# Fourth selection and placing one token step later, two late tiles inside the last step

## The diff under test

- `choose(3)` and `rank(3)` move from step 13 to step 14, `place(3)` from step 13 to the end of step 14.
- In step 14, ScalarE rounds the transposed probabilities (`high_p`) ahead of the exponentials of tile 15, instead of behind them.
- Late tiles 0 and 1 are transposed, rounded, multiplied and copied inside step 15, ahead of attention 15 on TensorE, in the two banks of `scores_ps`; the late tiles behind the loop are 2 to 11.
- GpSimd: `norm_factors(3)` goes ahead of the step's multiplication in step 5; `put_tile(7)` goes ahead of it in step 13 and `put_tile(8)` behind it; `put_tile(9)` goes to step 15, and tiles 10 to 15 are put behind the last second norm (before: 12 to 15).

```diff
--- before.py
+++ after.py
@@ -213,9 +213,13 @@
         part_ps, ctiles_ps, tiles_ps, end_ps = [route[:, c:c + E] for c in (112, 120, 128, 136)]
         last_ps = xT_ps[:, 256:256 + T * E]
         cmp_ps = route[:, 160:160 + Q * E].rearrange("p (j e) -> p j e", e=E)
-        lhT_ps = [pT_ps[z % 2] if z < NB else bank[2 + (z - NB) % 2] for z in range(T)]
+        EARLY = 2
+        early_ps = [scores_ps[:, 512 * z:512 * z + 512] for z in range(EARLY)]
+        lhT_ps = [early_ps[z] if z < EARLY else pT_ps[z % 2] if z < NB else bank[2 + (z - NB) % 2] for z in range(T)]
         sum_ps = [bank[4], scores_ps[:, 0:512], scores_ps[:, 512:1024], bank[5]]
-        late_ps = [[att_ps, scores_ps[:, 0:512], scores_ps[:, 512:1024]][z % 3] if z < NB else sum_ps[z - NB] for z in range(T)]
+        late_ps = [early_ps[z][:, D:2 * D] if z < EARLY else
+                   ([att_ps, scores_ps[:, 0:512], scores_ps[:, 512:1024]][z % 3] if z < NB else sum_ps[z - NB])[:, 0:D]
+                   for z in range(T)]
         diag = [late_hid[:, n, 0:P] for n in range(2 * (T - NB))]
 
         gT_ps = [bank[3], bank[2]]
@@ -635,13 +639,12 @@
                 w, m = t - 1, t + 1
                 if inside(w):
                     second_norm(w)
-                if 6 <= t < T - 3:
+                if t == 5:
+                    norm_factors(3)
+                if 6 <= t < T - 2:
                     put_tile(t - 6)
-                if t == T - 2:
-                    put_tile(8, [1])
                 if t == T - 1:
-                    put_tile(10)
-                    put_tile(11)
+                    put_tile(9)
                 if inside(m):
 
                     pool.wait_ge(inv_done, m + 1)
@@ -650,8 +653,6 @@
                                             ALU.mult).then_inc(norm_done, 1)
                 if t == 0:
                     shared_low()
-                if t == 5:
-                    norm_factors(3)
                 if t - 2 in BY_POOL:
                     hidden(t - 2)
                 if 1 <= t < 1 + E // 2:
@@ -668,14 +669,11 @@
                     nc.gpsimd.tensor_tensor(Wd_lo[:, part, :], raw_d[n][:, z, :, :],
                                             Wd_hi[:, part, :].bitcast(F32), ALU.subtract).then_inc(wd_lo_done, 1)
                 if t == T - 3:
-                    put_tile(7)
-                    put_tile(8, [0])
-                if t == T - 2:
-                    put_tile(9)
+                    put_tile(8)
 
             token_loop(step, between, first=-3)
             second_norm(T - 1)
-            for t in range(BATCHES[4][0], T):
+            for t in range(10, T):
                 put_tile(t)
             pool.wait_ge(tile_row_done, 1)
             for n in (2, 3):
@@ -832,9 +830,16 @@
                 nc.scalar.activation(lhT[z % 2][:, :, :], lhT_ps[z][0:FH, 0:2 * P].rearrange("p (k s) -> p k s", k=2),
                                      ACT.Copy).then_inc(lhT_done, 1)
 
+            def late_copy(z):
+                act.wait_ge(late_done, z + 1)
+                nc.scalar.activation(late_out[:, z, :], late_ps[z], ACT.Copy).then_inc(late_read, 1)
+
             def step(t, q):
                 u, v, m, w, n = t + 2, t - 2, t + 1, t - 1, t + 3
-                if t == 1:
+                if t == T - 2:
+                    high_p(t)
+                    exponentials(m)
+                elif t == 1:
                     high_x(u)
                     exponentials(m)
                 else:
@@ -842,7 +847,11 @@
                         exponentials(m)
                     if inside(u):
                         high_x(u)
-                high_p(t)
+                if t != T - 2:
+                    high_p(t)
+                if t == T - 1:
+                    late_hidden(0)
+                    late_hidden(1)
                 if inside(n):
                     norm_x(n)
                 if inside(v):
@@ -852,6 +861,9 @@
                     if t == T - 1:
                         round_down(3)
                     high_xn2(w, 1 - q)
+                if t == T - 1:
+                    late_copy(0)
+                    late_copy(1)
                 if 1 <= t < 1 + E // 2:
                     for e in (2 * t - 2, 2 * t - 1):
 
@@ -862,18 +874,14 @@
 
             token_loop(step)
 
-            def late_copy(z):
-                act.wait_ge(late_done, z + 1)
-                nc.scalar.activation(late_out[:, z, :], late_ps[z][:, 0:D], ACT.Copy).then_inc(late_read, 1)
-
             gates_of_shared(T - 2)
             second_norm(T - 1)
-            late_hidden(0)
+            late_hidden(2)
             high_xn2(T - 1, (T - 1) % 2)
-            late_hidden(1)
-            late_copy(0)
+            late_hidden(3)
+            late_copy(2)
             gates_of_shared(T - 1)
-            for z in range(2, NB):
+            for z in range(4, NB):
                 late_hidden(z)
                 if z < NB - 1:
                     late_copy(z - 1)
@@ -923,7 +931,7 @@
                 store(act, c)
             for z in range(NB, T):
                 act.wait_ge(tail_summed, z - NB + 1)
-                nc.scalar.activation(x_sb[:, z, :], late_ps[z][:, 0:D], ACT.Copy).then_inc(tail_copied, 1)
+                nc.scalar.activation(x_sb[:, z, :], late_ps[z], ACT.Copy).then_inc(tail_copied, 1)
                 if z % 2:
                     act.wait_ge(tail_copied, z - NB + 1)
                     store(act, z // 2)
@@ -1168,10 +1176,10 @@
                     sum_rows(m)
                 if 1 <= t < 4:
                     norm_stats(range(9 + 2 * t, min(11 + 2 * t, T)))
-                if t == T - 3:
-                    choose(3)
                 if inside(v) and v not in BY_POOL:
                     hidden(v)
+                if t == T - 2:
+                    choose(3)
                 if inside(u):
                     max_rows(u)
                 if inside(w) and t < T - 2:
@@ -1179,14 +1187,14 @@
                 if inside(u):
                     subtract(u)
                 for b, (_, z) in enumerate(BATCHES):
-                    if t == (z + 1 if b == 3 else z + 2) and b >= MOVED:
-                        place(b)
                     if z + 1 == t and b > 3:
                         choose(b)
                 if inside(t):
                     second_norm(t)
                 if t >= T - 2:
                     low_xn2(w, 1 - q)
+                if t == T - 2:
+                    place(3)
 
             dve.wait_ge(const_route, 10)
             dve.wait_ge(ld_misc, 64)
@@ -1433,13 +1441,13 @@
 
             def late_down(z):
                 pe.wait_ge(lhT_done, z + 1)
-                after(pe, late_read, min(z, NB) - 2)
+                after(pe, late_read, 2 if z == 2 else min(z, NB) - 2)
                 for k in range(2):
-                    mm = nc.tensor.matmul(late_ps[z][:, 0:D], lhT[z % 2][:, k, :], Wds[:, k, :], start=(k == 0), stop=(k == 1 and z < NB))
+                    mm = nc.tensor.matmul(late_ps[z], lhT[z % 2][:, k, :], Wds[:, k, :], start=(k == 0), stop=(k == 1 and z < NB))
                 mm.then_inc(late_done, 1)
 
             def tail_sum(z, weights, rows, last=False):
-                mm = nc.tensor.matmul(late_ps[z][:, 0:D], weights, rows, start=False, stop=last)
+                mm = nc.tensor.matmul(late_ps[z], weights, rows, start=False, stop=last)
                 if last:
                     mm.then_inc(tail_summed, 1)
 
@@ -1525,14 +1533,20 @@
                 for b, (_, z) in enumerate(BATCHES):
                     if z + 2 == t and b != 3:
                         rank(b)
+                if t == T - 1:
+                    pe.wait_ge(sub_done, T)
+                    late_transpose(0)
+                    late_transpose(1)
+                    late_down(0)
+                    late_down(1)
                 if inside(w) and t < T - 2:
                     transpose_xn2(w)
                 if inside(t):
                     attention(t)
-                if t == T - 3:
-                    rank(3)
                 if t >= T - 2:
                     transpose_xn2(w)
+                if t == T - 2:
+                    rank(3)
 
             pe.wait_ge(A_done, 4)
             transpose_x(0)
@@ -1554,21 +1568,21 @@
             rank(4)
             shared_up(T - 2, T % 2)
             pe.wait_ge(pT_lo_done, 2 * T)
-            late_transpose(0)
-            late_transpose(1)
+            late_transpose(2)
+            late_transpose(3)
             transpose_xn2(T - 1)
             pe.wait_ge(x2_done, T)
-            late_down(0)
+            late_down(2)
             rank(5)
             shared_up(T - 1, (T - 1) % 2)
-            late_transpose(2)
-            late_down(1)
-            late_transpose(3)
+            late_transpose(4)
+            late_down(3)
+            late_transpose(5)
             rank(6)
             nc.tensor.matmul(last_ps, ones_r[:, :], mask[:, :, :].rearrange("p t e -> p (t e)"), start=True, stop=True)
```

(4 more changed lines are left out.)

## The program it belongs to

```python
def reference(x, ctx, g_xattn, g_ffn, ...):      # x (2,1024,256), ctx (2,64,256)
    x = x + tanh(g_xattn) * xattn(layernorm(x), ctx)   # 16 heads of 64, softmax over 64 keys
    h = layernorm(x)                                   # (2048, 256)
    scores = sigmoid(h @ W_router)                     # 8 experts
    _, sel = top_k(scores + expert_bias, 2)
    w = take_along_axis(scores, sel, 1);  w = w / (w.sum(-1) + 1e-20)
    shared = silu(h @ Wg_s) * (h @ Wu_s) @ Wd_s        # F = 192
    routed = sum over the two chosen e of  w_e * (silu(h @ Wg[e]) * (h @ Wu[e]) @ Wd[e])
    return x + tanh(g_ffn) * (shared + routed)
```

## Baseline

| what | value |
|---|---|
| median of 3 runs | 307.86 us (304.25 to 309.23) |
| the profiled execution: time / span | 305.99 us / 304.2 us |
| busy share of the span: PE, DVE, ACT, POOL | 91%, 79%, 53%, 57% |
| fourth selection `choose(3)` on DVE | 157.29 to 160.01 us |
| its placing, `place(3)`, on DVE | 163.17 to 163.90 us |
| attention of tile 13 on PE ends, of tile 14, of tile 15 | 160.7, 171.2, 176.9 us |
| statistics of the last second norm done (DVE) | 178.42 us |
| last late tile's products end on PE | 196.2 us |

### Profiler output for the unedited kernel

One profiled execution on the slowest core, in us unless ns is written; L12 is line 12 of the kernel. 1 busy time (PEld: TensorE's weight loads), 2 busy tenths in 40 slices (PEclk: granted clock), 3 DMA queues, 4 the chain that ended last, 5 costly groups with the idle time before them and its releaser, 6 DMA issues.

```text
span 304.2 us, 6562 instructions
## 1 busy us (share of the span) xinstructions
PE 277.8 (91%) x1746; PEld 249.2 (82%) x1747; DVE 239.6 (79%) x691; ACT 159.8 (53%) x414; POOL 172.9 (57%) x234
## 2 busy tenths in 40 slices
PE   2899989999999899999996978988799999999994
PEld 1788768898897798999886966877699899999983
DVE  0489989999999789989989477379877776777694
ACT  1453475666766555573553243654355555556631
POOL 8012226787758876887855877638635344444440
PEclk9999999999999999999998699999999999999999
DMA  6999994133359999913121123322334343435797
GB/s 191 365 285 326 267 298 129 42 98 104 103 170 306 307 304 321 269 45 106 35 70 56 53 78 106 100 55 73 101 110 120 108 111 111 126 113 166 260 316 239
DMA packets 45007, 49.74 MB, mean 164 GB/s; under 512 B 3929, under 2 KB 41651, under 8 KB 44979
## 3 DMA queue, kind: packets, MB, share of 16 engines
q1 hardware_dynamic: 39938, 39.37, 45.0%
q0 software_dynamic: 3408, 8.46, 8.2%
q10 hardware_dynamic: 1632, 1.57, 1.5%
HBM read 21.67 MB, written 28.64 MB: 165 GB/s over the span
## 4 chain that ended last, share of the span: by engine, by line
PE 54%; DVE 26%; issue 7%; ACT 5%; POOL 3%; DMA 3%; SPq 1%; DVEq 0%; ACTq 0%; POOLq 0%
PE bank L1401 6%; PE bank L1403 5%; PE bank L1402 5%; PE scores_ps L1401 4%; PE scores_ps L1403 4%; PE scores_ps L1402 4%; DVE pT_lo L1129 4%; DVE probs L1152 4%; DVE row_sum L1136 3%; PE bank L1347 3%; DVE row_max L1146 3%; DMA Wk_sb<-in_L_xattn_Wk_dram 3%; PE bank L1598 2%; PE scores_ps L1438 2%; PE bank L1438 2%
## 5 line engine op out<-in xcount | busy, mean ns | idle before, releaser
L699 POOL DMA_INDIRECT routed_dram<-probs,sct_idx x39 | 38.4, 983 | 50.4 <-ACT probs L911 49.0
L649 POOL TENSOR_TENSOR probs<-probs,row_inv 128x1024 f32<-128x1024 f32 x16 | 30.5, 1909 | 25.8 <-DVE row_inv L1140 25.6
L1401 PE MATMUL bank<-AB_hi,pT_hi 128*128 128x256 f32 x128 | 38.1, 298 | 2.2 <-DVE pT_lo L1129 2.2
L613 POOL DMA_INDIRECT rows_dram<-xn,slot_i x32 | 32.0, 1001 | 12.5 <-issue 10.5
L1403 PE MATMUL bank<-AB_hi,pT_lo 128*128 128x256 f32 x128 | 36.8, 288 | 0.0
L1402 PE MATMUL bank<-AB_lo,pT_hi 128*128 128x256 f32 x128 | 36.8, 288 | 0.0
L768 ACT ACTIVATE probs<-probs 128x1024 f32<-128x1024 f32 x16 | 16.9, 1058 | 29.2 <-DVE probs L1152 29.2
L1401 PE MATMUL scores_ps<-AB_hi,xnT_hi 128*128 128x512 f32 x64 | 26.5, 414 | 1.9 <-DVE xnT_lo L1122 1.7
L1401 PEld LDWEIGHTS bank<-AB_hi,pT_hi 128*128 128x128 f32 x128 | 25.2, 197 | 2.7 <-issue 2.5
L1403 PE MATMUL scores_ps<-AB_hi,xnT_lo 128*128 128x512 f32 x64 | 25.3, 395 | 0.0
L1402 PE MATMUL scores_ps<-AB_lo,xnT_hi 128*128 128x512 f32 x64 | 25.3, 395 | 0.0
(11 more groups left out here) (248 smaller groups left out, 884.4 us busy)
## 6 DMA issues: line engine op xcount, KB each, us to landing
rows_dram<-pad_rows SPq DMA_DIRECT2D x10, 1040.0 KB, 15.8
rows_dram<-pad_rows SPq DMA_DIRECT2D x8, 780.0 KB, 12.6
AB_free<-routed_dram SPq DMA_DIRECT2D x8, 512.0 KB, 4.8
probs<-rows_dram SPq DMA_DIRECT2D x30, 130.0 KB, 2.1
raw_buf<-in_L_ffn_Wg_dram SPq DMA_DIRECT2D x8, 192.0 KB, 2.5
raw_buf<-in_L_ffn_Wu_dram SPq DMA_DIRECT2D x8, 192.0 KB, 2.9
out_dram<-x_sb ACTq DMA_DIRECT2D x6, 256.0 KB, 2.9
pT_hi<-rows_dram SPq DMA_DIRECT2D x9, 130.0 KB, 2.1
```

The costliest lines, as they stand in the source:

```text
L613: nc.gpsimd.indirect_dma_start(rows_dram[:, :], bass.IndirectOffsetOnAxis(ap=slot_i[:, t, k:k + 1], axis=0), xn2[:, t % KEEP, :], None).th ...
L649: nc.gpsimd.tensor_tensor(pr, pr, row_inv[:, :].unsqueeze(2).to_broadcast([P, H, KV]), ALU.mult).then_inc(norm_done, 1)
L699: nc.gpsimd.indirect_dma_start(routed_dram[:, :], bass.IndirectOffsetOnAxis(ap=sct_idx[(k - 2) % (2 * RING)][:, 0:1], axis=0), y_sb[ks][:, ...
L1401: nc.tensor.matmul(out_ap, a_hi, b_hi, start=first, stop=False)
```

## On the chip

New time over old: 1.0144, so slower.

The changed kernel took 311.21 us (median of 9 runs, 310.01 to 312.16) and the kernel before 307.36 us (9 runs, 304.25 to 311.54). The ratio is 1.0144, with a 95% interval of 1.0109 to 1.0180: slower by about 4 us, clear of the noise and under 2%. The traced execution took 311.68 us, its span 309.9 us.

A forecast was written before the change was run, and what follows sets the result against it. The first gather, waiting for the last of twelve puts, was to bound the loop's start: no credit for the late string's 4 us, +1.4 and about +0.6, so +2 us on 307.9; predicted 309.6 us, range 305.5 to 312.5.

The forecast's parts named there:

- Attention 14: On TensorE, freed of about 2.7 us of selection: start near 163.1 us, end near 165.9 instead of 171.2.
- Attention 15: On TensorE, behind the moved selection and two late tiles: to end near 175.6 us instead of 176.9.
- The row of puts: Twelve indirect DMAs behind the last norm, before eight: four more are 5.0 us, about 2 given back, end near 193.7.
- the late string: Late tiles behind attention 15, two fewer: end near 192 us instead of 196, off the path, no credit for 4 us.
- The term of the gather: First gather, waiting for all rows, goes near 197.1 us; expert loop's first rounding near 199.8 instead of 198.39, +1.4 us.
- The clock term: TensorE idles some 6 us ahead of the expert loop; 0.5 to 1 us added for the lower clock.
- The strongest rival: Attention 15 ends 4 us earlier, twelve puts end by 190 us, about 4 us reaches the loop: 304 us; no separate chance.
- The two late tiles ahead of attention 15: In step 14's account, two late tiles of 1.09 us each stand ahead of attention 15 on TensorE.

## Looking back

### Why the prediction was right, and where it missed

The main cause of the measured outcome is the reordering of GpSimd's row scatters: twelve indirect DMAs instead of eight stand behind the last second norm. Moving only that on the kernel before gave 312.96 us, ratio 1.0204 (1.0096 to 1.0312); undoing only that in the changed kernel, tiles 10 and 11 put in step 15, brought it back to 1.0014 (0.9971 to 1.0056) of the kernel before. The whole change measured 1.0144 (1.0109 to 1.0180), 311.21 against 307.36 us.

- Direction and range held, clear of the noise. The prediction said that the last put would end later than before and hold the first gather back, at 309.6 us in a range of 305.5 to 312.5. That is in part luck: its terms give 2 us (and 309.9, not 309.6, on its base of 307.9), where the measured loss is 4 us, and the start of the loop moved by another cause and three to four times as far as it said.
- Attention 14 was to start near 163.1 us and end near 165.9: it started at 162.06 and ended near 165.1. Attention 15 was to end near 175.6: 175.6, and 175.9 in a second trace. But a second trace of the kernel before has it at 174.2 and not 176.9, so a lead over the kernel before isn't shown. So the moved selection frees 3.7 us in one step and gives most of it back in the next, by 2.08 us of waiting for the selection and by the two late tiles ahead of attention 15. With eight puts behind the last norm and the late tiles behind the loop, the kernel with the moved selection took 305.09 us, 0.9952 (0.9911 to 0.9994) of the kernel before: its whole worth.
- The row of puts was sized at 1.26 us each, four more of them less 2 us from an earlier last norm, the last to end near 193.7. It ended at 194.95 and, in the second trace, at 196.07. Most of the rest is a pause of 1.77 and 2.55 us ahead of tile 15's puts, which wait for the last placing. The 2 us from the norm stand only against the first trace of the kernel before: its puts behind the norm start at 180.79 us there and at 178.79 in its second trace, those of the changed kernel at 178.52 and 178.85.
- The step that failed is the one that took the late string, TensorE's products of the late tiles behind the loop over the tokens, off the path: it was to end 4 us earlier than before (near 192 us instead of 196.2, counted to the end of tile 9; near 194 instead of 198.0 with the last two tiles), and TensorE was then to idle some 6 us for the gather. It ended at 203.4 us and 202.4 us in the two traces, TensorE had no idle time behind it, and it set the loop's start. The term of the gather was mis-sized with it: 1.4 us were given for the start of the loop, and it moved from 198.39 to 203.83, or 202.78, 4.4 to 5.4 us (from the 197.18 of the second trace of the kernel before, 5.6 to 6.7). While the puts followed each other, VectorE and ScalarE took up TensorE's results 3 to 7 us late, ScalarE's roundings and copies of the late tiles among them, so TensorE idled 1.82 and 3.88 us: VectorE's last placing started at 192.07 although TensorE had counted by 185.94. It went on 1.1 us after the tenth put ended, and tile 15's own puts need that placing, so, if the lateness lasts until the puts pause, the row of ready puts decides how long it lasts: ten here, six in the kernel before.
- That the lateness hangs on the puts without a pause is borne out by a pause, in one trace: 2.3 us of other GpSimd work after the sixth put, and ScalarE and VectorE went on 1.25 and 1.4 us after that put had ended, VectorE's last placing at 187.11 us instead of 192.07 and 193.19. In five other traces VectorE's longest wait ended 1.1 to 1.9 us after the row of puts had paused. The lateness is not a full stop, and its end isn't tied to the pause in every case: in the two traces of the changed kernel ScalarE took up a result in the middle of the row, at 187.09 and 187.48 us, 3 us late; in the kernel with the moved selection alone it did so 2.7 us late and 0.2 us ahead of the row's end; and in the first trace of the kernel before the last placing came at once, in the middle of a row. What in the chip holds the hand-over stays open: the runs don't tell a late signal from a late taking up.
- The clock term was the right kind, in the wrong place: 0.5 to 1 us was added for idling ahead of the loop. In the changed kernel there was no such idling, and from the loop's start on it took 106.1 and 106.0 us, the kernel before 105.8 and 106.4. Instead the low clock fell on the late string (0.51 and 0.50 in the windows from 190 to 200 us, a tile at 2.1 us instead of 1.09). With a pause of 2.3 us in the row of twelve puts it fell on the loop, which then took 108.2 us against 105.8 to 106.4: about 2 us.
- The strongest rival, attention 15 ending 4 us earlier than thought so that the late string's gain of 4 us reached the loop, didn't come about. Attention 15 ended within 0.3 us of the forecast in both traces.
- The two late tiles ahead of attention 15 were priced at 1.09 us each and took 2.5 us together (169.90 to 172.39 us in the first trace). With eight puts behind the last norm, moving them there took the kernel with the moved selection from 305.09 to 308.32 us, 0.9952 to 1.0014 of the kernel before: a cost of 2 to 3 us that the prediction didn't have, since it took attention 15 alone as what they delay. So the return to the kernel before's time with tiles 10 and 11 put early is a gain of the moved selection and a loss by the late tiles. Why they cost this much is open, and no run took them back alone with twelve puts behind the norm.

### What to carry to other kernels

Work that feeds a join should be counted from the join backwards: twelve short DMAs of 1.27 us each behind the last norm are 15 us, and a shorter string on another engine can't repay them. Before a queue is pushed past a late event, look where the queue idled: here GpSimd idled 4.30 us ahead of the last norm, from 172.48 us on, with tile 10's rows ready (in another kernel that put them early, their put started at 172.02 us without a wait). And a gain in the middle is worth only what the last of the parallel strings lets through: attention 14 gained 6.1 us at its end in one pair of traces and 4.3 in the other, and the loop started 4.4 to 6.7 us later.

### What was unexpected of the hardware

While indirect DMAs followed each other at 1.27 us on GpSimd, VectorE went on up to 6.9 us after the TensorE work that it needed had ended, and ScalarE up to 6.6. In six traces VectorE's longest such wait ended 1.1 to 1.9 us after the last put of an unbroken row: 190.96 to 192.07, 190.22 to 191.47, 191.29 to 193.19, 176.78 to 178.03, 186.15 to 187.46 and 185.70 to 186.95 us. The first trace of the kernel before lacks it (0.17 us of waiting ahead of the last placing), and in a trace of the kernel with the moved selection alone ScalarE went on at 176.78 us, just ahead of the end of the row at 176.97. Each of these late ones is a hand-over from TensorE; one from ScalarE to TensorE took 0.05 us in the same stretch (188.91 to 188.96). The Trainium skill, page "DMA: Bandwidth & Descriptors", section "SWDGE vs HWDGE vs iDMA", says that GpSimd builds the descriptors of such DMAs in software and writes them to rings in SBUF; the traces show GpSimd 0.96 us busy for each, but no run here shows whether those rings have a part in the delay.
